# Three waits of the load queue on the scores of the first pairs, in a cross-attention and feed-forward kernel on eight cores

### What does this kernel compute?

```python
def reference(x, ctx, pos, mask, Wq, Wk, Wv, Wo, w_gate, w_up, w_down):
    q = rope(layernorm(x) @ Wq, pos)          # 32 heads of 128
    k = rope(ctx @ Wk, pos); v = ctx @ Wv     # 8 heads of 128
    scores = where(mask == 0, -1e9, q @ k.T / sqrt(128))
    x = x + (softmax(scores) @ v) @ Wo
    # ternary: scale * clip(round(W / scale), -1, 1), scale = mean(abs(W))
    h = layernorm(x)
    h = silu(oct_linear(h, ternary(w_gate))) * oct_linear(h, ternary(w_up))
    return x + oct_linear(h, ternary(w_down))
```

### Which lines change?

The first output weights are issued ahead of the third group's key and query weights. Three waits are put into the queue of SyncE: the third group's weights wait until scores(0) are done, the feed-forward weights and their signs until scores(1) are done, and the second group's output weights, with everything behind them (the fourth group's weights first), until scores(2) are done.

```diff
                 load_v(1, k)
             load_kq(1)
             load_v(1, 3)
+            load_o(0)
+            sp.wait_ge(s_done, 1)
             load_kq(2)
-            load_o(0)
+            sp.wait_ge(s_done, 2)
             for w in range(2):
                 sp.dma_start(gu_raw[w], w_gu[w]).then_inc(gu_in[w], 16)
             sp.dma_start(down_raw[:, :], w_down).then_inc(down_in, 16)
             sp.dma_start(signs[:, :], signs_in).then_inc(signs_in_sem, 16)
+            sp.wait_ge(s_done, 3)
             load_o(1)
             for g in range(RAW_BUFS, KV_HEADS):
                 load_kq(g)
```

### What did one profiled run look like?

The page is one execution under the profiler, slowest core; times in us unless marked ns, Lnnn a source line. Parts: engine busy times, 40 slices in busy tenths (PEclk is TensorE's granted clock), DMA queues, the critical chain, the costliest instruction groups (busy, mean ns, idle before and its releaser), DMA issues.

```text
span 206.6 us, 3808 instructions; the slowest of 8 cores (203.6 to 206.6 us)
## 1 busy us (share of the span) xinstructions
PE 194.6 (94%) x1378; PEld 154.9 (75%) x1378; DVE 126.9 (61%) x229; ACT 100.9 (49%) x291; POOL 82.8 (40%) x114
## 2 busy tenths in 40 slices
PE   7699999998999999799999989999989999999993
PEld 6237787888799888779889788897974446788880
DVE  2405756598866398988989997977433045522322
ACT  2305332456487436436444938775458504644440
POOL 4100123042503055728498489256252920433331
PEclk9999988996999999999999999999999999999998
DMA  6998999980750068029209506121141000000101
GB/s 156 221 284 245 293 323 331 311 288 16 264 195 3 0 207 247 6 76 312 69 3 296 165 3 230 56 62 34 54 157 63 5 0 0 3 0 5 51 3 51
DMA packets 14051, 26.27 MB, mean 127 GB/s; under 512 B 1552, under 2 KB 8208, under 8 KB 13008
## 3 DMA queue, kind: packets, MB, share of 16 engines
q1 hardware_dynamic: 13664, 25.24, 39.5%
q10 hardware_dynamic: 272, 0.52, 0.8%
q0 software_dynamic: 96, 0.26, 0.4%
HBM read 24.24 MB, written 0.52 MB: 120 GB/s over the span
## 4 chain that ended last, share of the span: by engine, by line
PE 65%; DVE 15%; DMA 5%; issue 5%; ACT 4%; POOL 3%; SPq 1%; POOLq 0%; DVEq 0%; ACTq 0%
PE ps L751 19%; PE ps L797 10%; PE ps L882 8%; PE ps L740 7%; DMA m_gu<-in_wqkv 5%; PE ps L801 5%; DVE by_sin L530 5%; PE ps L893 4%; PE ps L762 4%; PE ps L784 3%; PE ps L729 3%; DVE wo_lo L571 3%; DVE by_cos L527 2%; DVE wq_lo L547 1%; POOL m_down L385 1%
## 5 line engine op out<-in xcount | busy, mean ns | idle before, releaser
L337 POOL TENSOR_TENSOR q_rot<-by_cos,by_sin 128x512 f32<-128x512 f32 x16 | 20.6, 1288 | 31.7 <-DVE by_sin L530 31.7
L422 ACT ACTIVATE probs<-ps,neg_max 128x64 f32<-128x64 f32 x64 | 19.2, 313 | 16.5 <-DVE neg_max L566 16.4
L342 POOL TENSOR_TENSOR probs<-probs,row_inv 128x256 f32<-128x256 f32 x16 | 9.8, 613 | 42.2 <-DVE row_inv L583 42.2
L751 PE MATMUL ps<-xr_hi,wq_hi 128*128 128x256 f32 x128 | 23.0, 303 | 3.2 <-DVE by_sin L530 3.2
L882 PEld LDWEIGHTS ps<-c_t,m_gu 128*128 128x128 f16 x352 | 21.3, 98 | 5.4 <-ACT by_cos L511 0.6
L882 PE MATMUL ps<-c_t,m_gu 128*128 128x128 f16 x352 | 22.9, 219 | 0.3 <-ACT by_cos L511 0.3
L547 DVE TENSOR_TENSOR wq_lo<-raw,wq_hi 128x1024 fp32r<-128x1024 f32 x16 | 21.8, 1364 | 1.7 <-ACT wq_hi L447 1.5
L751 PEld LDWEIGHTS ps<-xr_hi,wq_hi 128*128 128x128 f32 x128 | 18.2, 197 | 6.2 <-issue 6.1
L530 DVE SCALAR_TENSOR_TENSOR by_sin<-ps,sin_t 64x512 f32<-64x512 f32 x32 | 22.0, 689 | 0.4
L447 ACT ACTIVATE wq_hi<-raw 128x1024 fp32r<-128x1024 f32 x16 | 16.9, 1058 | 10.9 <-PE ps L751 7.0
L751 PE MATMUL ps<-xr_lo,wq_hi 128*128 128x256 f32 x128 | 21.3, 291 | 0.0
(11 more groups left out here) (106 smaller groups left out, 352.3 us busy)
## 6 DMA issues: line engine op xcount, KB each, us to landing
raw<-in_wqkv SPq DMA_DIRECT2D x7, 1280.0 KB, 10.0
wo<-in_wo SPq DMA_DIRECT2D x8, 1024.0 KB, 5.6
m_gu<-in_wqkv SPq DMA_DIRECT2D x8, 256.0 KB, 8.2
raw<-in_wqkv SPq DMA_DIRECT2D x2, 512.0 KB, 8.5
h_hi<-in_w_gu SPq DMA_DIRECT2D x1, 704.0 KB, 14.4
h_lo<-in_w_gu SPq DMA_DIRECT2D x1, 704.0 KB, 15.6
raw<-tern_d SPq DMA_DIRECT2D x32, 22.0 KB, 1.9
acc<-in_x ACTq DMA_DIRECT2D x1, 512.0 KB, 3.8
```

Of the source, the lines that this page charges most:

```text
L337: pool.tensor_tensor(q_rot[n % Q_BUFS][:, :, :, :].rearrange("p b h q -> p h b q"), by_sequence(by_cos[n % 2][:, :, :]), by_sequence(by_si ...
L422: ins = act.activation(probs[n % 2][:, b, :], s_bank(n)[:, b * SEQ:(b + 1) * SEQ], ACT.Exp, bias=neg_max[:, n % 2, b:b + 1], accum_out=row ...
L751: ins = pe.matmul(q_ps[:, j, :], a[:, k, c], b[:, k, :], start=(s == 0), stop=(s == len(steps) - 1))
```

### How fast was the old version?

| what | value |
|---|---|
| time, median of 3 runs | 209.54 us |
| fastest run | 208.6 us |
| the profiled execution's own time | 208.36 us |
| its span, slowest core | 206.6 us |
| spans of the 8 cores | 203.6 to 206.6 us |
| TensorE (PE) busy | 194.6 us (94%) |
| VectorE (DVE) busy | 126.9 us (61%) |
| ScalarE (ACT) busy | 100.9 us (49%) |
| GpSimd (POOL) busy | 82.8 us (40%) |
| TensorE's share of the chain that ended last | 65% |
| moved by the DMA engines | 26.27 MB, mean 127 GB/s |

### What did the forecast say?

The prediction took TensorE and the VectorE steps between its products as the bound. Up to 1 us ScalarE loss, about covered by room, and at most 0.3 us VectorE gain summed to 0 to +0.5 us: 209.6 us, between 208.0 and 211.7 us.

### Faster or slower?

The edit cost 3.2% of the run time.

The kernel after takes 215.5 us (median; 215.2 to 216.13), the kernel before on the same chip 209.07 us. The ratio is 1.0319, with a 95% interval of 1.0258 to 1.0381: 3% slower. Measured a second time, beside other executions of the kernel before, it was 1.0306 [1.0259, 1.0353]. All ratios leave out executions in which one die was over 1% slower than the other at a lower clock, or that came out more than 1.5% above the fastest: here one of the kernel before (479.51 us) and two of the kernel after (216.13 and 232.2 us), and the medians without them are 208.6 and 215.43 us.

A forecast was written before the change was run, and what follows sets the result against it.

The forecast's parts named there:

- TensorE and the VectorE steps bind the stretch, transfers end no wait there: From the first scores on, TensorE and VectorE steps between its products bind; no transfer ends a wait after 21 us.
- The third group's weights land by 37.3 us, 1.3 us ahead: Released at scores(0)'s end, 31.0 us; quickest load 6.1 us, landed by about 37.3 us, before weight_hi(4) at 38.6 us.
- Feed-forward weights cost nothing: Released near 39.5 us and read behind weight_hi(6), after 56 us, so no cost.
- The fourth group's weights take 8.5 us in a burst, land at 54.5 to 56 us, and ScalarE loses 1 us at most: After scores(2), 2.36 MB with the second output weights take about 8.5 us; weight_hi(6) starts at 55.0 us, ScalarE loses up to 1 us.
- TensorE has about 1 us of room at the head outputs: Head outputs at 61.25 us, TensorE's next need of ScalarE, leave about the up to 1 us ScalarE may lose.
- Quieter transfers bring VectorE up to 0.3 us: Transfers from 20 to 46 us fall quiet for some microseconds; VectorE's weight splitting may gain 0.3 us at most.
- The strongest way to a slower end, 214 us: Eight cores release loads together, each lands 4 us later; ScalarE stalls at weight_hi(4) and weight_hi(6), TensorE behind it: 214 us.

### Why was the prediction wrong?

It forecast 209.6 us, between 208.0 and 211.7 us, and gave slower by over 2% a chance of 0.06. Measured were 215.5 us.

**The main cause.** The third new wait starts the key and query weights of the fourth group, 1,280 KB behind 1,024 KB of output weights, only when scores(2) are done. Their reader is ScalarE's splitting step weight_hi(6). Before, they were issued at 24.5 to 26.3 us and landed at 46.3 to 48.5 us, 3.8 to 8.3 us ahead of it. Now they are issued at 45.1 to 48.4 us and land at 55.1 to 60.5 us. ScalarE, which works in order, waits up to 5.92 us for them, and the transposed probabilities that stand behind them in its queue come late to TensorE, which stands still for up to 4.96 us and then runs at half clock for some microseconds. With all three waits kept and only this load moved ahead of the output weights, the kernel took 209.25 us, a ratio of 1.005 instead of 1.032. With the third wait alone it was 213.19 us (1.023), with only the first two 211.65 us (1.014), where feed-forward weights stood ahead of the same load.

**Point by point.**

- *TensorE and the VectorE steps bind the stretch, transfers end no wait there.* This held for the kernel before. The change turned a transfer into the one that ends a wait.
- *The third group's weights land by 37.3 us, 1.3 us ahead.* No cost was forecast, and none was seen on TensorE. The size was off: the prediction took 6.1 us, the quickest load on one core, and the loads took 6.3 to 8.7 us and landed at 37.3 to 41.0 us. On four cores ScalarE did wait for them, 0.3 to 1.9 us longer than for queries(2) before, which was absorbed before TensorE.
- *Feed-forward weights cost nothing.* In the kernel after they landed 10 us or more before their reader. With the third wait removed, though, they stood right in front of the fourth group's load, released by the second wait, and the kernel was still 1.4% slower.
- *The fourth group's weights take 8.5 us in a burst, land at 54.5 to 56 us, and ScalarE loses 1 us at most.* This is the step that failed. In the kernel after the load took 9.4 to 13.2 us from issue to landing, 11.3 us in the mean, and landed at 55.1 to 60.5 us; ScalarE lost 1.45 to 5.92 us. Both terms, the length of the burst and the start of its reader, had been read from one core. The burst of the same two loads in the kernel before took, from the issue of its second load, 8.3 us on that core, the quickest of the eight, and up to 10.9 us on core 5, 9.8 us in the mean. And on the core that was read queries(4) had run at a lower granted clock, so weight_hi(6) began 10.2 us after scores(2) started, while on the seven others it was 8.6 to 8.8 us. Worked out from these rows, an estimate: the burst is 1.5 us longer in the mean, or the reader comes 1.6 us earlier, and either alone is more than the 1 us of room; the end is set by the core on which a slow load meets an early reader. On the slower cores after, the burst took longer than any of these rows, and that part stays open (below).
- *TensorE has about 1 us of room at the head outputs.* Right: 1.03 to 1.08 us over the eight cores before. But nothing was said of what follows once it is used up. A standstill of 3.77 us on core 0 cost 6.48 us, because the next 5.2 us ran at a granted clock of 0.50. With 36 products of constants (8.2 us) put in its place the clock stayed at 1.00 (core 7).
- *Quieter transfers bring VectorE up to 0.3 us.* Nothing of it was seen: the splitting of the query weights took 1,342 to 1,396 ns each over the eight cores before, and 1,342 to 1,414 ns after.
- *The strongest way to a slower end, 214 us.* That was the mechanism that came about: loads released together, ScalarE stalled at weight_hi(6), TensorE behind it. Its condition, a landing 4 us later than reckoned, was met on the slowest cores (60.5 us). Its 214 us had no term for the low clock behind the pause, which added 1.7 to 2.8 us to the pause's own length on the five slowest cores. Its chance was small because the landing had been sized from one core.

What stays open: the same pair of loads took 9.8 us (mean of the cores) in the kernel before at 50 to 54 us, 10.8 us with the third wait alone, and 11.3 us in the kernel after. Holding back the loads behind (third output weights, fifth group's weights) until this one had landed changed it by 0.2 to 0.5 us only. Feed-forward loads were still in flight in the kernel after and not with the third wait alone, and these two differ by 0.5 us. The rest, as the spread over the cores, was not settled.

### What carries over to other kernels?

A load that is delayed to the point of need is best sized by its landing on the slowest core against the earliest reader of any core, and not by one core alone. Look also at what stands ahead of it in its queue: changing the places of two neighbouring loads took away about five sixths of the 3%. And where ScalarE or another in-order engine reads the load, everything behind that read is late with it, and a TensorE that stands still can pay a second time in its clock.

### What did the runs show of the hardware?

A standstill does not cost its own length alone. Over the 16 cores of the two profiles of the kernel after, waits of 0.50 to 1.73 us cost 0.07 to 0.12 us more than their length between scores(3) and scores(4); waits of 2.13 us and more cost 1.6 to 3.0 us more. With the loads behind the fourth group's held until it had landed, waits of 1.77 and 1.91 us already cost 1.7 us more on two cores, and with the third wait removed one of 2.45 us cost 0.07 us more: the length alone does not decide. Core 7 after, with a wait of 2.13 us, shows the fall in the middle of the row of output products:

```profile
64.86 0.71 PE L787 MATMUL ps<-pt,v_all 64*128 64x128 f32 x8 [2.13 <-ACT pt L419]
...
66.09 0.40 PE L800 MATMUL ps<-wo_hi,o_lo 128*128 128x512 f32 x1
66.32 0.52 PE L800 MATMUL ps<-wo_hi,o_hi 128*128 128x512 f32 x1
66.64 0.63 PE L800 MATMUL ps<-wo_lo,o_hi 128*128 128x512 f32 x1
```

The first three instructions take 0.40 to 0.50 us, the fourth 0.52 us, those behind it 0.63 us: the clock fell when TensorE was already at work again, after the pause.

The eight cores are not alike in what a load of the same size costs. In the kernel before, 1,024 KB of output weights issued at 70 to 73 us, into a queue with nothing in it, took 4.8 to 7.3 us over the cores of one execution. In the burst of the kernel after core 0 moved 244 and 253 GB/s in its two full slices, then 320. The Trainium skill, "HBM Reference", Specifications (TRN2), says that two cores share an HBM domain and gives about 358 GB/s for each when both stream; the burst here stayed below that, and whether the sharing makes the spread was not tested.
